# Relation rows of the woven block: stores issued by ScalarE instead of SyncE, ring of six

## The edit

All stores of the block are taken out of SyncE's program and put into ScalarE's: one in the steps n from 10 on with n % 7 in 0, 2, 4, 5 (four in seven steps) while the matrix is built, five after each node tile of the loop that serves the end of layer 0 and layer 1, the rest at its end. The ring of this block has six buffers instead of four. The scratch tile of the degree counts is laid over the one-hots' tile, which is no longer used by then. `store` and `fetch` are as they were.

```diff
-        work = RelationRows(nc, c, k, "rl", *relation)
+        work = RelationRows(nc, c, k, "rl", *relation, False, 6)
...
-        junk = k.sb("ly_junk", [P, MW], F8)
+        junk = oh[:, :, :, :].rearrange("p a b c -> p (a b c)").bitcast(F8)[:, 0:MW]
...
             def _(sp):
...
-                    if b >= Q:
-                        work.store(sp, stored, stored + work.RING + 1)
-                        stored += work.RING + 1
                 for n in range(done, 2 * NT):
                     tile_out(n)
                     tile_in(n + 2)
...
-                    upto = min(stored + work.RING, work.pairs)
-                    work.store(sp, stored, upto)
-                    stored = upto
                 for n in range(2 * NT, 3 * NT - 2):
                     tile_in(n + 2)
-                    upto = min(stored + work.RING - 1, work.pairs)
-                    work.store(sp, stored, upto)
-                    stored = upto
-                work.store(sp, stored, work.pairs)
-                work.stored(sp)
...
+                def relation_rows(count):
+                    nonlocal stored
+                    upto = min(stored + count, work.pairs)
+                    work.store(act, stored, upto)
+                    stored = upto
+
                 for n in range(steps + PER):
                     if n < STRIPS:
                         places(n)
                     if 0 < n <= STRIPS:
                         keep(n - 1)
+                    if n >= 10 and n % 7 in (0, 2, 4, 5):
+                        relation_rows(1)
...
                 for n in range(NT - 1, 2 * NT):
                     turned(n)
                     high(n)
                     middle(n)
+                    relation_rows(5)
                     d = n - NT
...
+                relation_rows(work.pairs)
+                work.stored(act)
```

More of the change, by code:

```diff
@@ L1085, in _ @@
                 tile_in(1)
-                stored = done = 0
+                done = 0
                 for b in range(BATCHES_S):
@@ L1227, in middle @@
                     nc.scalar.activation(g[1 - n // NT][:, n % NT, 0:D], rest[:, :], ACT.Copy).then_inc(s_q1, 1)
+                stored = 0
+                def relation_rows(count):
[3 more added lines that the diff above has]
+                    stored = upto
                 for n in range(steps + PER):
@@ L1393, with __init__ @@
 class RelationRows:
-    RING = 4
-    def __init__(self, nc, c, k, name, r_table, out, first, tiles, alone=False):
+    def __init__(self, nc, c, k, name, r_table, out, first, tiles, alone=False, ring=4):
+        self.RING = ring
         self.c, self.table, self.first, self.pairs = c, r_table, first, tiles // 2
```

## The computation

```python
# first graph block: three layers over 3125 nodes, 103125 edges
for i in range(3):
    agg = segment_sum(h[src], dst, num_segments=N) / deg
    z = agg @ Wl[i] + b[i] + h @ Wr[i]
    z = (z - rmean[i]) * rsqrt(rvar[i] + EPS) * gamma[i] + beta[i]
    if i != L - 1:
        z = relu(z)
    h = z + h
...
# second graph block, one relation row per edge
r_uv = r_hc[edge_type]
m = clifford_linear(h_src * r_uv, msg_w, msg_b)
gate = sigmoid(r_uv.reshape(r_uv.shape[0], -1) @ gate_w.T + gate_b)
```

## The kernel as it stood

| What | Value |
|---|---|
| median of 3 runs | 3633.7 us (3631.19 to 3638.78) |
| profiled execution | 3636.02 us, its span 3634.2 us |
| gathers of the block, first and last start | 278.2 and 1240.7 us, 608 of them, median 946 ns |
| stores of the block, first and last start | 317.8 and 1244.6 us, 304 of them, median 3.9 us to landing |
| SyncE's waits for gathers ahead of stores in this block | 515.4 us, 215 times, longest 8.3 us |
| GpSimd's waits for stores ahead of gathers | 186.1 us, 90 times, longest 33.3 us |
| TensorE busy in 400 to 500 us, in 900 to 1000 us | 79.98 us, 100.00 us |

### One profiled run, no edit

One profiled execution on the slowest core, in us unless ns is written; L12 is line 12 of the kernel. 1 busy time (PEld: TensorE's weight loads), 2 busy tenths in 40 slices (PEclk: granted clock), 3 DMA queues, 4 the chain that ended last, 5 costly groups with the idle time before them and its releaser, 6 DMA issues. The chain is left out here.

```text
span 3634.2 us, 51269 instructions
## 1 busy us (share of the span) xinstructions
PE 2513.8 (69%) x14030; PEld 1920.2 (53%) x14030; DVE 1374.4 (38%) x4069; ACT 1404.1 (39%) x3615; POOL 1946.2 (54%) x1964
## 2 busy tenths in 40 slices
PE   0157787979999956887017766666666666799990
PEld 0124465657878845776014444444444435688890
DVE  4167687852221132000764444444444436100003
ACT  0036465645660022332024444444444433455550
POOL 0454555667777416663537777777777760111105
PEclk9998898999999967998556677666676767899995
DMA  2673555568888635565347777777777751532213
GB/s 107 213 241 114 174 172 172 176 197 255 250 252 244 187 104 174 184 200 168 98 141 207 203 202 205 204 201 201 201 205 204 205 159 49 186 109 82 81 30 107
DMA packets 345833, 623.91 MB, mean 172 GB/s; under 512 B 83475, under 2 KB 158553, under 8 KB 344791
## 3 DMA queue, kind: packets, MB, share of 16 engines
q1 hardware_dynamic: 243783, 347.05, 29.1%
q0 software_dynamic: 96080, 267.82, 27.1%
q10 hardware_dynamic: 5728, 6.11, 0.5%
HBM read 454.94 MB, written 167.49 MB: 171 GB/s over the span
## 5 line engine op out<-in xcount | busy, mean ns | idle before, releaser
L608 POOL DMA_INDIRECT agg_r_rows<-h_table,parts_and_x x856 | 861.5, 1006 | 322.7 <-issue 213.8
L657 PE MATMUL agg_r_sums<-agg_r_rows,agg_r_onehot 128*128 128x257 f32 x1712 | 705.3, 561 | 379.0 <-DVE agg_r_rows L629 330.1
L1415 POOL DMA_INDIRECT rl_buf<-r_table,kinds x608 | 616.3, 1014 | 349.2 <-DMA relation_rows<-rl_buf 186.1
L657 PEld LDWEIGHTS agg_r_sums<-agg_r_rows,agg_r_onehot 128*128 128x128 f32 x1712 | 430.9, 275 | 637.2 <-issue 572.8
L629 DVE TENSOR_TENSOR agg_r_rows<-agg_r_rows,agg_r_rel 128x514 f32<-128x514 f32 x428 | 298.9, 698 | 645.6 <-DMA agg_r_rows<-h_table,parts_and_x 643.9
L575 ACT ACTIVATE agg_r_gap<-iota,parts_and_x 128x128 f32<-128x128 f32 x856 | 295.1, 392 | 492.7 <-PE agg_r_sums L657 461.0
L1941 POOL DMA_INDIRECT f_xb<-xn_table,f_token x120 | 114.5, 954 | 574.8 <-PE f_pX L1750 443.4
L1760 PE MATMUL f_pH<-f_xT,f_w 128*128 128x128 f32 x2816 | 363.3, 289 | 77.3 <-DMA f_w<-in_L_ffn_w 57.2
L1760 PEld LDWEIGHTS f_pH<-f_xT,f_w 128*128 128x128 f32 x2816 | 346.9, 202 | 110.2 <-DMA f_w<-in_L_ffn_w 62.1
L1136 PE MATMUL ly_acc<-parts,matrix 128*128 128x256 bf16 x1250 | 343.7, 275 | 0.0
L1134 PE MATMUL ly_acc<-parts,matrix 128*128 128x257 bf16 (+1 forms) x1250 | 342.1, 274 | 0.0
(11 more groups left out here) (373 smaller groups left out, 3476.9 us busy)
## 6 DMA issues: line engine op xcount, KB each, us to landing
agg_r_rel<-relation_rows SPq DMA_DIRECT2D x428, 260.0 KB, 3.1
relation_rows<-rl_buf SPq DMA_DIRECT2D x304, 260.0 KB, 3.9
f_w<-in_L_ffn_W SPq DMA_DIRECT2D x28, 1024.0 KB, 5.7
f_w<-in_L_ffn_w SPq DMA_DIRECT2D x38, 512.0 KB, 6.1
relation_rows<-f_rr_buf POOLq DMA_DIRECT2D x60, 260.0 KB, 2.6
f_ys<-f_yb SPq DMA_DIRECT2D x120, 128.0 KB, 1.7
agg_r_rows<-h_table,parts_and_x POOLq DMA_INDIRECT x856, 3.4
ly_zin<-zh SPq DMA_DIRECT2D x50, 256.0 KB, 4.4
```

What stands on the lines that cost most here:

```text
L608: pool.indirect_dma_start(rows[:, n % SLOTS, t, :], None, table, bass.IndirectOffsetOnAxis(ap=indices[:, t:t + 1], axis=0)).then_inc(s_row ...
L657: last = nc.tensor.matmul(sums[:, n % BANKS, 0:used], onehot[:, n % BANKS, t, :], rows[:, n % SLOTS, t, 0:used], start=t == 0, stop=t == 1)
L1415: pool.indirect_dma_start(self.buf[:, n, g, :], None, self.table, bass.IndirectOffsetOnAxis(ap=self.c.kinds[:, at:at + 1], axis=0)).then_i ...
```

## Expected

The prediction took VectorE and TensorE, nearly level, to bound layer 0, and GpSimd's gathers, holding ScalarE and hence TensorE, to bound layer 1. Terms -65 + 50 = -15 us gave 3619 us, range 3575 to 3655.

## Timing with the edit

The kernel now needs 0.65% more time.

The changed kernel takes 3658.05 us (median of 5 runs, 3652.89 to 3666.85) against 3633.7 us before: ratio 1.0065, 95% interval 1.0047 to 1.0084. It is slower by about 24 us. The profiled execution took 3652.89 us and has a span of 3651.1 us. The stage behind this block starts its first load at 1313.46 us instead of 1286.50 us, 27.0 us later. What follows, which the change leaves alone, took 2337.6 us in this execution and 2347.7 us in the one before, so single executions of two kernels compare only to some 10 us.

A forecast was written before the change was run, and what follows sets the result against it.

The forecast's parts named there:

- The gain in layer 0: Matrix building beside layer 0: with stores off SyncE, most of VectorE's 63.7 and TensorE's 84.5 us returns, 65 us gained.
- That layer 1 loses through ScalarE: Layer 1: ScalarE, with hardly any slack, waits for gathers and holds TensorE; 44 us, with slower fetches and landing 50 us lost.
- The issuing: Layer 1: ScalarE's starting of five stores per tile, given no term; over 0.3 us each only in the slower case.
- the sum: Whole block: 65 us gained in layer 0 against 50 us lost in layer 1, -15 us.
- The slower case: Layer 1 holes lower TensorE's clock or stores cost ScalarE over 0.3 us each; layer 0 returns 45 us; near 3655 us.
- Layer 2: Under layer 2, which TensorE fills for about 200 us: the remaining 55 pairs need 138 us, off the path.

## Review

### Why the prediction was wrong

The prediction was 3619 us, from 65 us gained in layer 0 and 50 us lost in layer 1. The kernel took 3658.05 us, above the range, and slower than before where it was forecast faster.

**The main cause.** In layer 1 ScalarE issues five stores a tile in line, on the chain that TensorE waits for. With four stores a tile, issued while ScalarE's long instructions run, the otherwise same kernel took 3569.24 us. The gain in layer 0 is about 64 us of kernel time, the loss in layer 1 about 89 us.

**The gain in layer 0: right.** I had said that SyncE's waits for gathers delayed node tiles, and that most of TensorE's 84.5 us behind VectorE's one-hots would come back, about 65 us. That wait fell to 17.3 us, VectorE's wait for node tiles (63.7 us) is gone, and the last strip came 73.6 us earlier. Stores spread four over seven steps did not slow ScalarE's part: TensorE was 92 to 96% busy in each of the four 100 us windows from 300 us on. How much of the gain the ring of six would have given with the stores left on SyncE, no run shows.

**That layer 1 loses through ScalarE: right in kind.** I had said that ScalarE has no slack and that TensorE waits for its transposed copy. TensorE waited for it in each of 24 tiles, 70.5 us in all. With layer 1's stores back on SyncE, four a tile, the kernel took 3569.41 us.

**The issuing, which the sum put at nothing: the step that failed.** The sum charged layer 1 by the gathers' pace alone (five pairs at 2.5 us make 12.5 us a tile), 44 us and then 50 us, and left the issuing of stores on ScalarE to the case in which the kernel ends slower. Measured, a tile took 14.07 instead of 10.25 us, 91.5 us over 24 tiles, with up to 11.1 us more ahead of them. The missing part is the place of the issuing, as four kernels show in which ScalarE issues the stores and only their number and place differ:

| stores per tile | while ScalarE's long instructions run | in line, ahead of the degree counts |
|---|---|---|
| 4 | 10.16 us a tile, 3569.24 us | 11.55 us a tile, 3600.27 us |
| 5 | 12.59 us a tile, 3614.89 us | 14.07 us a tile, 3658.05 us |

Five stores instead of four, both hidden, cost 2.43 us a tile, 58 us over 24 tiles and 45.7 us of the kernel's time: here GpSimd never stopped, so this is the gathers' pace, and the 50 us for it were about right. The place in line costs another 1.48 us a tile at five stores, 35.5 us over 24 tiles and 43.2 us of the kernel's time, where the sum had nothing; at four it costs 1.39 us a tile. With 64.5 us gained, 45.7 us and 43.2 us lost, the kernel ends 24.4 us slower, as measured.

That split holds in this order only. With the gathers halved so that ScalarE hardly waits, five stores in line still took 13.29 us a tile, 3.04 of the 3.82 us lost: taken first, the issuing is most of the loss. In the changed kernel the two do not simply stand behind each other. GpSimd made 70 gathers in 100 us where it can make 80, and stood 43.1 us waiting for buffers: ScalarE comes late to its burst, the ring of six is full by then, and GpSimd stops.

**The slower case.** I had named it at 3655 us, with two ways there: over 0.3 us a store of issuing, or a falling clock, and only 45 us back in layer 0. The first held: four stores in line left a hole of 1.73 us, five one of 2.86 us. The second held too: after 6.00 us of idleness TensorE ran its four matmuls in 3.78 us instead of 1.88 us, with a mean granted clock of 0.93 in that stretch, 1.2 GHz for part of it, where it had been 1.00. ScalarE's mean wait for them was 66.1 / 24 = 2.75 us, against 47.7 / 23 = 2.07 us in the kernel with four stores in line, whose clock stayed at 1.00; by this difference the clock cost about 0.7 us a tile (an estimate). The Trainium skill, "TensorE: Matmul & The Clock Gate", section "What's actually happening", has the two levels and ties the lower one to idleness; this trace agrees. The layer 0 part of that case did not hold, so that the case came near the measured time (3655 against 3658 us) is in part luck: it had both the gain and the loss too small.

**The price that I missed in the rows.** The trace before had it: a store's row on SyncE's queue took 337 ns in the median and up to 1831 ns. On a queue of its own I took that for free. In line, ScalarE can't start its next instruction until all five are out: in one tile a burst of five starts at 966.45 us and ends at 970.37 us, and the degree count behind it starts at 970.41 us. The Trainium skill, "DMA: Bandwidth & Descriptors", section "Issuing engines are not separate DMA queues", says that starting DMAs from several engines at once saves only the sequencer's time for starting them, "which is usually small relative to the DMA itself". For a store by itself the trace agrees, 0.34 us against 3.3 us to landing; yet on ScalarE the hole of 2.86 us for five stores is 28% of a 10.25 us tile.

**Layer 2: right.** The remaining pairs were off the path in the changed kernel: its last gather starts at 1247.9 us, TensorE's small sum at 1309.0 us. With four stores a tile and no loss in layer 1 they were on it at the end: TensorE's small sum started at 1206.6 us with layer 1's stores on SyncE, and the last store was issued at 1217.7 us.

### What to carry to other kernels

Count the free time of the engine that is to issue, not only its busy share: ScalarE was 69% busy here and had little free time on the chain, as it spent the rest of a tile waiting for TensorE and VectorE, which answer to its own copies. A DMA issued behind a long instruction and ahead of the wait for that instruction was free; the same one in line, between two steps of the chain, cost 0.4 to 0.6 us. And ask of a store no more than its producer can supply in the same period, because a wait that held nobody on SyncE in layer 1 holds the whole chain on an engine that computes: here four a tile matched the gathers and five did not.

### What the runs showed of the hardware that was not expected

- Stores of 260 KB issued back to back by ScalarE left a hole of 1.73 us a tile when there were four and 2.86 us when there were five. Within single bursts of five in the kernel with halved gathers the first four took 2.15 and 2.17 us, and the fifth 1.00 and 1.77 us more. The row of a store that is alone in the queue is 0.34 us. No gather was waited for there, and the runs don't show what the fifth store waits for.
- Halving the gathers did not let GpSimd run ahead. It made 36 to 38 gathers in each 100 us from 850 us on, which is what five stores in each 13.29 us take, and stood 182.3 us of 340 us waiting for buffers.
- With SyncE issuing the stores while ScalarE still waited for the same buffers a tile took 15.61 us, worse than with both on ScalarE (14.07 us).
